# Group averages taken with negated matrices, and aggregation straight into the matmul's operand

**Trace summary.** One profiled execution on the slowest core, in us unless ns is written; L12 is line 12 of the kernel. 1 busy time (PEld: TensorE's weight loads), 2 busy tenths in 40 slices (PEclk: granted clock), 3 DMA queues, 4 the chain that ended last, 5 costly groups with the idle time before them and its releaser, 6 DMA issues.

```text
span 601.0 us, 12033 instructions; the slowest of 8 cores (593.2 to 601.0 us)
## 1 busy us (share of the span) xinstructions
PE 558.7 (93%) x3614; PEld 535.9 (89%) x3614; DVE 546.2 (91%) x1863; ACT 367.3 (61%) x976; POOL 310.6 (52%) x492
## 2 busy tenths in 40 slices
PE   6779999999999999999989999999999999999985
PEld 6779998998989899898989899898989989899884
DVE  7558899999999999999999999999999999979875
ACT  2547764756767475766657476666747666675621
POOL 1337753666545355664535566554546665455410
PEclk8979999999999999999999999999999999999968
DMA  8913333333133343413333342323434331121000
GB/s 203 244 49 107 106 105 107 119 106 94 36 97 118 105 121 105 117 51 79 100 105 119 106 118 71 85 72 105 120 106 119 93 94 42 52 67 61 7 8 20
DMA packets 15739, 56.15 MB, mean 93 GB/s; under 512 B 2743, under 2 KB 8252, under 8 KB 12604
## 3 DMA queue, kind: packets, MB, share of 16 engines
q1 hardware_dynamic: 15676, 55.40, 32.4%
HBM read 52.25 MB, written 3.15 MB: 92 GB/s over the span
## 4 chain that ended last, share of the span: by engine, by line
issue 39%; POOL 35%; POOLq 13%; PE 5%; SPq 3%; DMA 2%; DVE 2%; ACT 0%; DVEq 0%; ACTq 0%
POOL mixed L978 21%; POOLq L942 13%; POOL halves L989 6%; POOL halves L992 5%; DMA xT<-x_cols 2%; PE f_ps L424 2%; SPq L310 2%; POOL shift L964 1%; POOL shift L956 1%; PE lif_ps L439 1%; PE t_ps L447 1%; SPq L299 0%; POOL w_parts L972 0%; SPq L289 0%; DVE bn L636 0%
## 5 line engine op out<-in xcount | busy, mean ns | idle before, releaser
L978 POOL TENSOR_TENSOR mixed<-gelu,mixed 128x192 f32<-128x192 f32 x256 | 136.6, 566 | 15.7 <-DVE mixed L788 15.3
L339 PE MATMUL f_ps<-fc_w,xT 96*128 96x196 f32 x512 | 128.9, 332 | 9.2 <-ACT gelu L510 7.2
L379 PE MATMUL f_ps<-fc_main,hT_main 128*128 128x192 f32 x512 | 130.6, 336 | 3.2 <-DVE x L801 2.9
L962 POOL TENSOR_TENSOR rstd<-var,minus_half 128x2 f32<-128x2 f32 x32 | 27.6, 864 | 202.0 <-DVE var L718 202.0
L341 PE MATMUL f_ps<-fc_w,xT 97*128 97x196 f32 x512 | 126.9, 328 | 0.0
L380 PE MATMUL f_ps<-fc_tail,hT_tail 68*128 68x192 f32 x512 | 126.4, 328 | 0.0
L339 PEld LDWEIGHTS f_ps<-fc_w,xT 96*128 96x128 f32 x512 | 89.4, 190 | 14.4 <-ACT gelu L510 12.1
L379 PEld LDWEIGHTS f_ps<-fc_main,hT_main 128*128 128x128 f32 x512 | 85.5, 191 | 6.9 <-issue 6.1
L380 PEld LDWEIGHTS f_ps<-fc_tail,hT_tail 68*128 68x128 f32 x512 | 91.6, 192 | 0.0
L341 PEld LDWEIGHTS f_ps<-fc_w,xT 97*128 97x128 f32 x512 | 91.0, 189 | 0.0
L636 DVE BATCH_NORM_STATS2 bn<-xT 96x6 f32<-96x512 f32 x128 | 79.8, 675 | 7.4 <-DMA xT<-x_cols 7.4
(11 more groups left out here) (108 smaller groups left out, 1166.6 us busy)
## 6 DMA issues: line engine op xcount, KB each, us to landing
xT<-x_cols SPq DMA_DIRECT2D x32, 768.0 KB, 7.4
xs<-x_rows SPq DMA_DIRECT2D x32, 768.0 KB, 4.7
out<-result SPq DMA_DIRECT2D x32, 96.0 KB, 4.3
w_raw<-w_t SPq DMA_DIRECT2D x1, 576.0 KB
u<-w_t SPq DMA_DIRECT2D x1, 384.0 KB
u<-w_t SPq DMA_DIRECT2D x2, 192.0 KB
fc_w<-fc_cat SPq DMA_DIRECT2D x2, 73.5 KB
fc_main<-fc_rows SPq DMA_DIRECT2D x1, 96.0 KB
```

What stands on the lines that cost most here:

```text
L339: nc.tensor.matmul(f1_out[p % 2][:, a, :], cols[0:CUT, 0, tile], fc1_w[0:CUT, 0, :], start=True, stop=False)
L379: nc.tensor.matmul(f2_out[p % 2][:, a, :], hT_main[:, tile], fc2_main[:], start=True, stop=False)
L978: last = nc.gpsimd.tensor_tensor(mixed[i % 2][:, j, 0:C].rearrange("p (e u) -> p e u", e=E), gelu[i % 2][:, j, :].rearrange("p (e u) -> p ...
```

**Old kernel.**

| | before |
|---|---|
| time, median of 3 (us) | 601.13 (600.78 to 603.05) |
| profiled execution, span of its slowest core (us) | 601.0 |
| PE busy | 558.7 us (93%) |
| DVE busy | 546.2 us (91%), 1863 instructions |
| ACT busy | 367.3 us (61%) |
| POOL busy | 310.6 us (52%) |
| mean granted TensorE clock, core 7 | 0.976 |

**Computes.**

```python
def _gn(v, G=32, eps=1e-05):
    B_, H_, W_, C_ = v.shape
    g = v.reshape(B_, H_, W_, G, C_ // G)
    m = jnp.mean(g, axis=(1, 2, 4), keepdims=True)
    s = jnp.var(g, axis=(1, 2, 4), keepdims=True)
    return ((g - m) / jnp.sqrt(s + eps)).reshape(v.shape)
...
x = x + _L0_conv_ref(_gn(x), ...)   # router, top 2 of 4 experts, gelu
x = x + _L1_conv_ref(_gn(x), ...)   # W1, spikes over the images, W2, spikes
```

**Patch.** The matrix of averages and the mask are built with a minus sign, so that both group statistics arrive as minus the mean and minus the mean square. The aggregation of the first norm writes into the operand of the small matmul; its copy goes, and the mean square is made in place. Both instructions that negated the mean go. The square of the mean is added to the negated mean square less epsilon, and the last VectorE step multiplies by -1 and bounds in one instruction. The shift takes the group mean as it arrives. Waits move with this: the aggregation waits for the matmul of the image before, and the reads of the group statistics wait until GpSimd is through with the image before. Per image that is four VectorE instructions fewer. The steps of the norms are also placed anew among the other instructions of slots 3 to 8.

```diff
@@ -636,43 +633,39 @@
                     last = nc.vector.bn_stats(bn1[:, g, h, :], cols[0:CUT, g, half])
                 land(f"bn1 {g}", last)
 
-            def channel_means(g):
+            def channel_means(i, g):
                 need(f"bn1 {g}")
-                land(f"agg1 {g}", nc.vector.bn_aggr(agg1[:, g, :], bn1[:, g, :, :].rearrange("p h s -> p (h s)")))
+
+                dve.wait_ge(gn1_done, i)
+                land(f"agg1 {g}", nc.vector.bn_aggr(stat1[:, g, :], bn1[:, g, :, :].rearrange("p h s -> p (h s)")))
 
             def channel_mean_squares(i):
 
-                dve.wait_ge(gn1_done, i)
                 for g in range(2):
                     need(f"agg1 {g}")
-                    nc.vector.tensor_copy(stat1[:, g, 0:1], agg1[:, g, 0:1])
-                    last = nc.vector.scalar_tensor_tensor(stat1[:, g, 1:2], agg1[:, g, 0:1], agg1[:, g, 0:1],
-                                                          agg1[:, g, 1:2], ALU.mult, ALU.add)
+                    last = nc.vector.scalar_tensor_tensor(stat1[:, g, 1:2], stat1[:, g, 0:1], stat1[:, g, 0:1],
+                                                          stat1[:, g, 1:2], ALU.mult, ALU.add)
                 last.then_inc(stats1, 1)
 
             def read_groups1(i):
                 dve.wait_ge(gn1_done, i + 1)
+
+                dve.wait_ge(rstd1_ready, i)
                 nc.vector.tensor_copy(gstat1[:], gn1_out.rearrange("p (g k) -> p g k", g=2))\
                     .then_inc(gn1_read, 1)
 
-            def minus_means1(i):
+            def mean_square1(i):
                 dve.wait_ge(gn1_read, i + 1)
-
-                dve.wait_ge(rstd1_ready, i)
-                land("minus_mean1", nc.vector.tensor_scalar(minus_mean1[:], gstat1[:, :, 0], -1.0, None, ALU.mult))
-
-            def minus_mean_square1():
-                need("minus_mean1")
-                land("square1", nc.vector.tensor_tensor(square1[:], gstat1[:, :, 0], minus_mean1[:], ALU.mult))
-
-            def variance1():
+                land("square1", nc.vector.tensor_tensor(square1[:], gstat1[:, :, 0], gstat1[:, :, 0], ALU.mult))
+
+            def minus_variance1():
                 need("square1")
-                land("var1", nc.vector.scalar_tensor_tensor(var1[:], gstat1[:, :, 1], GN_EPS, square1[:], ALU.add,
+                land("var1", nc.vector.scalar_tensor_tensor(var1[:], gstat1[:, :, 1], -GN_EPS, square1[:], ALU.add,
                                                             ALU.add))
 
             def bounded_variance1():
                 need("var1")
-                nc.vector.tensor_scalar(var1[:], var1[:], GN_EPS, None, ALU.max).then_inc(var1_ready, 1)
+                nc.vector.tensor_scalar(var1[:], var1[:], -1.0, GN_EPS, ALU.mult, ALU.max).then_inc(var1_ready, 1)
 
             def sums_of_squares(t, h):
 
@@ -696,26 +689,22 @@
 
             def means2(t):
                 dve.wait_ge(gn2_read, t + 1)
+
+                dve.wait_ge(rstd2_ready, t)
                 land("stat2", nc.vector.tensor_reduce(stat2[:], picked2[:], AX.X, ALU.add))
 
-            def minus_means2(t):
+            def mean_square2():
                 need("stat2")
-
-                dve.wait_ge(rstd2_ready, t)
-                land("minus_mean2", nc.vector.tensor_scalar(minus_mean2[:], stat2[:, :, 0], -1.0, None, ALU.mult))
-
-            def minus_mean_square2():
-                need("minus_mean2")
-                land("square2", nc.vector.tensor_tensor(square2[:], stat2[:, :, 0], minus_mean2[:], ALU.mult))
-
-            def variance2(t):
+                land("square2", nc.vector.tensor_tensor(square2[:], stat2[:, :, 0], stat2[:, :, 0], ALU.mult))
+
+            def minus_variance2():
                 need("square2")
-                land("var2", nc.vector.scalar_tensor_tensor(var2[:], stat2[:, :, 1], GN_EPS, square2[:], ALU.add,
+                land("var2", nc.vector.scalar_tensor_tensor(var2[:], stat2[:, :, 1], -GN_EPS, square2[:], ALU.add,
                                                             ALU.add))
 
             def bounded_variance2():
                 need("var2")
-                nc.vector.tensor_scalar(var2[:], var2[:], GN_EPS, None, ALU.max).then_inc(var2_ready, 1)
+                nc.vector.tensor_scalar(var2[:], var2[:], -1.0, GN_EPS, ALU.mult, ALU.max).then_inc(var2_ready, 1)
 
             def low(q):
                 cols = slice(0, P * groups[q][1])
@@ -875,8 +864,8 @@
                         channel_stats(i + 2, slot - 1)
                     if slot == 3:
                         if norm:
-                            channel_means(0)
-                            channel_means(1)
+                            channel_means(i + 2, 0)
+                            channel_means(i + 2, 1)
                         if route:
                             compare_logits(i)
                             shift_logits()
@@ -897,33 +886,29 @@
                     if weigh:
                         exponentials()
                     if scales:
-                        minus_means2(s)
+                        mean_square2()
                     if weigh:
                         top_experts()
                     if scales:
-                        minus_mean_square2()
+                        minus_variance2()
                     if weigh:
                         sums_of_all()
                         sums_of_top()
                     if scales:
-                        variance2(s)
+                        bounded_variance2()
                     if weigh:
                         denominators()
-                    if scales:
-                        bounded_variance2()
-                    if weigh:
                         reciprocals()
                     if slot == 5 and route:
                         expert_weights(i)
                     if norm:
                         if slot == 6:
                             read_groups1(i + 2)
-                            minus_means1(i + 2)
                         elif slot == 7:
-                            minus_mean_square1()
+                            mean_square1(i + 2)
                     if norm:
                         if slot == 7:
-                            variance1()
+                            minus_variance1()
                         elif slot == 8:
                             bounded_variance1()
                     for q in plan["low"].get((i, slot), []):
@@ -953,7 +938,7 @@
                 pool.wait_ge(xhat_ready, i)
                 nc.gpsimd.tensor_tensor(rstd1[:], var1[:], minus_half[0:CUT, :].to_broadcast([CUT, 2]), ALU.pow)
                 fence()
-                nc.gpsimd.tensor_tensor(shift1[:], minus_mean1[:], rstd1[:], ALU.mult).then_inc(rstd1_ready, 1)
+                nc.gpsimd.tensor_tensor(shift1[:], gstat1[:, :, 0], rstd1[:], ALU.mult).then_inc(rstd1_ready, 1)
 
             def inverse_root2(t):
                 pool.wait_ge(var2_ready, t + 1)
@@ -961,7 +946,7 @@
                 pool.wait_ge(normed, t)
                 nc.gpsimd.tensor_tensor(rstd2[:], var2[:], minus_half[:].to_broadcast([P, 2]), ALU.pow)
                 fence()
-                nc.gpsimd.tensor_tensor(shift2[:], minus_mean2[:], rstd2[:], ALU.mult).then_inc(rstd2_ready, 1)
+                nc.gpsimd.tensor_tensor(shift2[:], stat2[:, :, 0], rstd2[:], ALU.mult).then_inc(rstd2_ready, 1)
 
             def weights_low(part):
                 pool.wait_ge(weights_hi, part + 1)
@@ -1022,9 +1007,9 @@
 
 
     group = np.arange(C) // per_group
-    average = ((group[:CUT, None] == group[None, :CUT]) / per_group).astype(np.float32)
+    average = (-(group[:CUT, None] == group[None, :CUT]).astype(np.float32) / per_group).astype(np.float32)
     mask = np.zeros((2 * P, GROUPS), np.float32)
-    mask[:C] = (group[:, None] == np.arange(GROUPS)[None, :]) / (per_group * H * W)
+    mask[:C] = -(group[:, None] == np.arange(GROUPS)[None, :]).astype(np.float32) / (per_group * H * W)
     shared = {
         "fc1_cat": np.concatenate([fc1_w.reshape(E * HID, C), router_w]).T,
         "fc1_b": fc1_b.reshape(1, E * HID),
```

More of the change, by code:

```diff
@@ L147, in spiking_moe_kernel @@
         bn1 = sb("bn1", [CUT, 2, 2, 6])
-        agg1 = sb("agg1", [CUT, 2, 2])
         stat1 = sb("stat1", [CUT, 2, 2])
@@ L152, in spiking_moe_kernel @@
         var1 = sb("var1", [CUT, 2])
-        minus_mean1 = sb("minus_mean1", [CUT, 2])
         rstd1 = sb("rstd1", [CUT, 2])
@@ L177, in spiking_moe_kernel @@
         stat2 = sb("stat2", [P, 2, 2])
-        minus_mean2 = sb("minus_mean2", [P, 2])
         square2 = sb("square2", [P, 2])
```

**Effect.** New time over old: 0.9768, so faster.

The changed kernel took 588.14 us (median of 4 runs), beside 602.09 us for the kernel before on the same chip. The ratio is 0.9768, with a 95% interval of 0.9737 to 0.9799: 14 us, or 2.3%, faster (1 - 0.9768 of 602).

The account below looks back on a forecast made before the run. VectorE was taken to lead, with TensorE nearly full: copies 0.14, first negation 0.1 and second 0.13 us make 0.37 us an image, 12 us in all; less a sixth, 601 - 10 = 591 us, range 583 to 600 us.

Parts of the forecast that it names:

- VectorE leads: Steady part: VectorE, 96.7 us busy of 100, goes from one instruction to the next while TensorE stands idle for it.
- the path gains in every image: Over 32 images: the 0.37 us saved per image lies on the path wherever VectorE leads, 12 us in all.
- The two copies at 0.14 us an image: VectorE's two copies of 142 ns: the mean square overlaps the copy ahead, so both cost about 0.14 us an image.
- The first norm's negation at 0.1 us: First norm, behind the copy out of PSUM: removal worth 0.1 us, since what comes next has waits of its own.
- The second norm's negation at 0.13 us an image: Second norm on VectorE: removal worth 0.13 us, as its chain is interleaved with the router's.
- no new wait would bite: Waits on GpSimd: none should bite, because GpSimd finished the previous image's shift long before.
- a sixth of the gain would be lost to TensorE: TensorE, only 4.4 us idle in 100: a sixth of the 12 us lost, leaving 10 us.
- The danger named: First norm's small steps stretch under GpSimd's products, delaying residual sums: 0.5 us an image, 607 us; slower by over 0.5%: 0.05.
- 32 images at 0.37 us: VectorE's saving per image from two copies and two negations, 0.37 us, counted over 32 images: 12 us.

**Why the prediction was right, and for which reasons it was not.**

The main cause of the 14 us is the removal of one VectorE instruction of 0.17 us, the first norm's negation, which counts in every second iteration. Iterations come in pairs, as the spiking network takes images by two: a long one (19.32 us before, 18.41 after) and a short one (15.28 us), 13 pairs in the steady part. The negation taken out alone brings 8.6 us (ratio 0.9857, 0.9797 to 0.9916) and shortens the long iteration from 19.32 to 18.53 us. The larger part of that is not its own time: the steps behind it run beside GpSimd's work, and they are stretched less when they come earlier. In the long iteration the spiking chain's membrane step (`v<-u`, 128x384) fell from 0.88 to 0.61 us beside GpSimd's eight products of expert outputs, and the first norm's variance step, on two values a partition, from 0.92 to 0.43 us, as it no longer meets GpSimd's sum of two halves of the residual (0.99 us). With that sum left out of the kernel before, and VectorE's program as it was, the variance step fell from 0.92 to 0.16 us and the long iteration to 18.66 us. That shows that this stretch is GpSimd's. The membrane step's is read from its rows in eight profiles: started 1.21 to 1.51 us behind the first product it always ends 2.09 to 2.11 us behind it, also in the one iteration where the products start 0.19 us later than usual.

Point by point:

- That VectorE leads and the kernel gets faster by about 10 us (591 us): the direction held; the size was 14 us, 588.14 us, inside the range.
- That the path gains in every image: wrong. Nearly all of it came from the long iterations, 19.32 to 18.41 us; the short ones went from 15.28 to 15.28 or 15.18 us, 0.5 us in all. There the last wait is for ScalarE's tanh, behind ScalarE's wait for TensorE. With the copies alone gone, VectorE's last step ahead of it (`u<-v,u`) ended 0.06 us before the tanh and VectorE then waited for it.
- The two copies at 0.14 us an image: near in the long iteration (0.12 us), but it counts once a pair. Alone they brought 2.3 us (ratio 0.9961, 0.9934 to 0.9988), where 32 x 0.14 is 4.5.
- The first norm's negation at 0.1 us: the step that failed most. With its wait for the copy to land it is worth 0.20 us in the long iteration, and 0.79 us with what it sets off. The reason given, that what comes next has waits of its own, is what failed: what came next was held by GpSimd, and for longer behind the negation (0.88 us) than without it (0.61 us). Of the wait alone little is left: put back into the kernel after, without the negation, it made the long iteration 18.49 us in place of 18.41.
- The second norm's negation at 0.13 us an image: wrong. The steps on either side of it start at the same offsets without it, because the router's dependent steps set them. Removed alone it made the kernel 4 us slower (ratio 1.0067, 1.0034 to 1.0100). Put back into the kernel after, it left the long iterations at 18.41 us and made the short ones 15.30 us, where seven of thirteen had taken 15.18: 0.7 us in all.
- That no new wait would bite: right. The copy of the first norm's group statistics, which now waits for GpSimd to be through with the image before, starts 4.69 us into the long iteration in both kernels.
- That a sixth of the gain would be lost to TensorE: it was lost by whole iterations instead, the short ones. In the long one TensorE's idle time fell from 0.90 us (19.32 - 18.42) to 0.24 us (18.41 - 18.17), so little is left to take there.
- The danger named, that small steps shift under GpSimd's long operations and stretch, for up to 607 us: the mechanism was right, and it was given the wrong sign. It is the main part of the gain: 0.59 of 0.91 us in the long iteration. The harm foreseen did appear, with 0.24 us on the first norm's bounding step after (0.39 us in place of 0.15), and with 0.74 us in seven of thirteen short iterations where only the second norm's negation was removed.

The sum came near by luck, because two errors offset: 32 images at 0.37 us were counted (12 us) where 13 long iterations at 0.32 us of own time are the truth (4 us), and 13 x 0.59 = 8 us of relief from collisions, 1 us in the first images and 0.5 us in the short iterations were not in it.

The parts do not add up when measured alone: 8.6 + 2.3 - 4.0 = 6.9 us against 14.0 for all. Most of the missing 7 us is the second norm's negation. In the steady part of the profiles its removal costs 4.8 us alone and saves 0.7 us in company. Alone, it lets GpSimd's products start 0.19 us earlier in seven of thirteen short iterations, and the first norm's negation, still there, takes 0.48 us in place of 0.17 and a later step 0.57 in place of 0.15 (16.02 us). In company, the products start as early in seven short iterations, and those take 15.18 us. Put back into the kernel after, the second norm's negation leaves a ratio of 0.9797 (0.9764 to 0.9831), so that the copies and the first norm's negation together are worth 12 us.

The Trainium skill, page "SBUF — State Buffer", section "Who interferes with whom", says that VectorE and GpSimd share a pair of SBUF ports, taken for a whole instruction, and that a VectorE instruction with two SBUF inputs contends with a GpSimd one that reads SBUF, while a reduction, or one with a single SBUF input outside the faster modes, does not. The trace agrees: the variance step (two SBUF inputs) took 0.92 us beside the sum and 0.16 without, a reduction beside such a sum stayed at 0.94 us, and the residual step, one of whose inputs is in PSUM, at 0.53 to 0.56 us throughout. The same section lets tensor_scalar contend in its faster modes; here the step that writes the spikes, a tensor_scalar, took 0.72 us beside the products and 0.41 elsewhere.

**What to carry to other kernels.**

Before you price a VectorE instruction by its duration, look at what stands behind it. A step on two values that ends with a neighbour of GpSimd's (0.92 us beside one of 0.99) may be waiting for it: leave the neighbour out and see, as here it fell to 0.16 us. Moving such a step by some tenths of a microsecond can be worth several times the instruction that you took away. Price a change by kind of iteration, and ask in each which engine ends it. Parts of such a change can't be judged one at a time either: the removal of the second norm's negation cost 4 us alone and saved 0.7 us of the steady part in company.

**What the runs showed of the hardware that was not expected.**

- A VectorE instruction's duration in the profile holds its wait for GpSimd, with no idle time ahead of it. The same 96x2 variance step has rows of 0.16 us (no sum of GpSimd's beside it), 0.43 us (beside the last of its products) and 0.92 us (beside its sum of 0.99 us).
- Fewer instructions on one engine made the program slower: GpSimd's products started 0.19 us earlier in seven of thirteen short iterations, and each of these took 0.74 us more.
- The stretch depends on the start by hundredths: the same membrane step took 0.68 us started at 4.69 us into the iteration (once, with the first norm's negation gone alone), 0.61 at 4.76, 0.56 at 4.89 and 0.88 at 4.96. Counted from the start of GpSimd's first product, its end falls on 2.10 or 2.57 us, and only starts near 1.6 us (and two at 2.02 and 2.03) pass with 0.54 to 0.56 us.
